# Edge-share window reads of the last node steps, placed one step further ahead on SyncE's queue

**Trace summary.** The page is one execution under the profiler, slowest core; times in us unless marked ns, Lnnn a source line. Parts: engine busy times, 40 slices in busy tenths (PEclk is TensorE's granted clock), DMA queues, the critical chain, the costliest instruction groups (busy, mean ns, idle before and its releaser), DMA issues.

```text
span 1115.7 us, 28133 instructions
## 1 busy us (share of the span) xinstructions
PE 1053.7 (94%) x6534; PEld 804.3 (72%) x6534; DVE 942.0 (84%) x3012; ACT 870.7 (78%) x2059; POOL 798.8 (72%) x794
## 2 busy tenths in 40 slices
PE   3689999999999999999999999999999999999971
PEld 2367777777777777777777777777777777777751
DVE  6568888988988988988888888888888889888872
ACT  0268888888888888888888888888888888887862
POOL 7777777777777777777777777777777777777200
PEclk9999999999999999999999999999999999999995
DMA  7268989999998999989999998999998999999760
GB/s 187 76 175 259 255 254 257 277 264 253 266 270 250 273 253 267 269 250 270 265 254 267 261 256 268 260 262 267 264 256 267 254 259 275 255 259 275 219 164 32
DMA packets 276571, 272.30 MB, mean 244 GB/s; under 512 B 35324, under 2 KB 201364, under 8 KB 276540
## 3 DMA queue, kind: packets, MB, share of 16 engines
q1 hardware_dynamic: 197594, 194.23, 61.5%
q0 software_dynamic: 25088, 51.43, 16.6%
q10 hardware_dynamic: 53858, 26.29, 8.3%
HBM read 194.34 MB, written 77.48 MB: 244 GB/s over the span
## 4 chain that ended last, share of the span: by engine, by line
PE 86%; DVE 4%; DMA 2%; ACT 2%; POOL 2%; issue 1%; SPq 1%; ACTq 0%; DVEq 0%; POOLq 0%
PE pZn L651 14%; PE pHn L639 14%; PE pHn L636 14%; PE pM L617 7%; PE pAU L626 7%; PE pXdH L611 7%; PE pXdH L613 7%; PE pXn L605 7%; PE pXs L596 4%; PE pXdH L596 4%; POOL xd L407 1%; DMA agw<-agu_d 1%; POOL xs L407 1%; DMA agu_d<-agu 1%; ACT on L764 1%
## 5 line engine op out<-in xcount | busy, mean ns | idle before, releaser
L407 POOL DMA_INDIRECT xs<-in_x_dram,gi x392 | 400.9, 1023 | 120.9 <-issue 119.1
L407 POOL DMA_INDIRECT xd<-in_x_dram,gi x392 | 393.9, 1005 | 119.5 <-issue 119.2
L764 ACT ACTIVATE on<-on,offset,rstd 128x128 f32<-128x128 f32 x784 | 322.7, 491 | 5.5 <-DVE offset L1059 5.4
L639 PEld LDWEIGHTS pHn<-lm,agw 128*128 128x128 f32 x1536 | 201.5, 191 | 93.0 <-issue 90.8
L651 PE MATMUL pZn<-u,hn 128*128 128x128 f32 x1568 | 208.3, 276 | 0.4 <-ACT hn L754 0.3
L639 PE MATMUL pHn<-lm,agw 128*128 128x128 f32 x1536 | 202.6, 275 | 0.6 <-DVE lm L1022 0.6
L636 PE MATMUL pHn<-xnT,u1a 128*128 128x512 f32 x384 | 196.6, 594 | 0.0
L651 PEld LDWEIGHTS pZn<-u,hn 128*128 128x128 f32 x1568 | 191.8, 193 | 1.1 <-ACT hn L754 1.1
L1041 DVE TENSOR_TENSOR on<-pZn,on 128x512 f32<-128x512 f32 x196 | 134.7, 687 | 54.6 <-PE pZn L651 51.0
L1045 DVE BATCH_NORM_STATS2 stats<-on 128x6 f32<-128x128 f32 x784 | 171.0, 281 | 6.7
L730 ACT ACTIVATE h<-h,b1c 128x512 f32<-128x512 f32 x98 | 70.8, 722 | 99.9 <-DVE h L1000 99.9
(11 more groups left out here) (105 smaller groups left out, 1179.4 us busy)
## 6 DMA issues: line engine op xcount, KB each, us to landing
agw<-agu_d SPq DMA_DIRECT2D x784, 64.5 KB
xn<-in_x_dram SPq DMA_DIRECT2D x98, 512.0 KB, 5.9
out_dram<-on SPq DMA_DIRECT2D x97, 512.0 KB
agu_d<-agu ACTq DMA_DIRECT2D x98, 258.0 KB
wb<-ws_d SPq DMA_DIRECT2D x98, 256.0 KB
mk<-mask_d SPq DMA_DIRECT2D x98, 128.0 KB
xs<-in_x_dram,gi POOLq DMA_INDIRECT x392
xd<-in_x_dram,gi POOLq DMA_INDIRECT x392
```

Of the source, the lines that this page charges most:

```text
L407: pool.indirect_dma_start(rows[:, u, j, :], None, x[:, :], bass.IndirectOffsetOnAxis(ap=gi[:, u, k, j:j + 1], axis=0)).then_inc(done, 16)
L639: last = nc.tensor.matmul(bk[:, :].rearrange("p (g j q) -> p j g q", j=G, q=P // G)[:, j], agw[:, u, b * G + j, 0:D], lm[:, b * G + j, :]. ...
L764: last = nc.scalar.activation(z, z, ACT.Identity, bias=offset[:, b, g:g + 1], scale=rstd[:, b, g:g + 1])
```

**Timings so far.**

| | before |
|---|---|
| median of 3 runs | 1115.15 us |
| profiled execution: its own time, its span | 1117.31 us, 1115.7 us |
| TensorE matmul busy | 1053.7 us (94%) |
| VectorE, ScalarE, GpSimd busy | 942.0 us (84%), 870.7 us (78%), 798.8 us (72%) |
| granted TensorE clock, mean of the span | 0.988 |
| chain of work that ended last | TensorE 86%, VectorE 4%, DMA 2%, ScalarE 2%, GpSimd 2% |
| HBM traffic | 244 GB/s over the span |

**Reference program.**

```python
msg_in = concatenate([h[src], h[dst], w[:, None]], axis=1)
msg = relu(msg_in @ W1 + b1) @ W2 + b2
agg = segment_max(msg, dst, num_segments=n)          # 0 where a node has no edge
upd_in = concatenate([h, agg], axis=1)
x = _layernorm(x + relu(upd_in @ U1 + c1) @ U2 + c2)
```

**Patch.** In the last iterations SyncE's program reads windows one node step earlier. Iteration 98 reads the windows of node steps 95 and 96, iteration 99 those of 97, iteration 100 none. Within an iteration windows still come before the node read, and the node read before the store.

```diff
             def iteration(i, u):
                 nxt, ahead, done = at(i, u, 1 - DELAY), at(i, u, 2 - DELAY), at(i, u, -DELAY - 1)
+                if isinstance(i, int) and R * i + u > STEPS:
+                    nxt = ahead
                 if real(*nxt):
                     if isinstance(i, int) and R * i + u == DELAY - 1:
                         sp.wait_ge(win_ok, 1)
                     window_loads(*nxt)
+                if isinstance(i, int) and R * i + u == STEPS:
+                    window_loads(*ahead)
                 if real(*ahead) and (not isinstance(i, int) or R * ahead[0] + ahead[1] > 1):
                     node_load(*ahead)
```

**Estimate beforehand.** TensorE bounds most of the span, SyncE's queue enters the chain in steps 94 to 97; step 97's slip of 7 to 8.7 us less 2.89 (4.2 to 5.8 later), plus 0 to 3 for clock: 1120.5 us, 1117.5 to 1124.

**Effect.** The edit cost 0.54% of the run time.

| | before | after |
|---|---|---|
| median | 1115.16 us (1114.87 to 1116.95, 4 runs) | 1121.76 us (1121.17 to 1123.5, 4 runs) |
| profiled execution: its own time, its span | 1117.31 us, 1115.7 us | 1121.28 us, 1119.7 us |
| granted TensorE clock, mean of the span | 0.988 | 0.987 |

The ratio after to before is 1.0054, with a 95% interval of 1.0039 to 1.0069: by this ratio the kernel got slower by 6.0 us (4.3 to 7.7). The medians lie 6.6 us apart.

The account below looks back on a forecast made before the run.

Parts of the forecast that it names:

- the slip: TensorE's transposes in the last node steps come later: about 6.6 us at step 96, 7 to 8.7 us at step 97.
- the clock's term: A longer TensorE idle stretch may bring the half clock, 0.50 in 1086 to 1090, one step forward: 0 to 3 us.
- The main cause: On SyncE's queue, step 96's node read waits behind eight more window reads: about 1.6 us register loads, 5.37 us issue.
- Reading step 97's windows a step earlier removes that wait: VectorE's first compare of step 97, at 1082.51 us, no longer waits 2.89 us for windows read too late.
- the case named as strongest on the other side: Node reads have unseen slack hiding their late arrival; only the 2.89 us wait goes: 1112.3 us; faster by over 0.2%: 0.06.

**Why the prediction was right, and which of its steps were not.**

The forecast was slower, 1120.5 us within 1117.5 to 1124; 1121.76 us was measured, against 1115.16 us before. The direction, the size and the place hold. One step had the wrong mechanism, and two terms were off in size, against each other: the slip was a little over its range and the clock's term under its own. That the figure came so near is in part luck.

**The main cause: the node reads of the last two steps stand behind window reads on SyncE's queue, and TensorE has to wait for them. Held.** The change moved window reads of edge shares ahead of node reads (rows of `x`, which TensorE transposes first in a step). The forecast was that step 96's node read goes out some 7 us later, and step 97's after its windows. Counted from ScalarE's store of the last edge shares, step 96's read moved from 5.67 to 12.80 us and step 97's from 13.64 to 23.29 us. TensorE then waited 6.17 and 1.76 us for node rows. With only these two reads put ahead of the windows again the kernel took 1115.35 us against 1116.65 us for the kernel before beside it (ratio 0.9985, 0.9974 to 0.9995): the order of the reads is the cause. That windows were read sooner is not: with only step 96's node read late, the windows of steps 96 and 97 left 0.26 and 1.56 us later than before, and the kernel still took 1119.61 us (ratio 1.0030).

**The slip of the transposes, foreseen as 6.6 us at step 96 and 7 to 8.7 us at step 97.** They measured 5.5 and 8.8 us. Step 96 was put too high because the rows of a node read landed sooner than assumed: 4.14 us from issue to the transposes (1071.34 to 1075.48) instead of 5.3. The 5.3 us were the time from issue to use in the kernel before, where the transposes did not wait for rows, and not the time that rows need to arrive. At step 97 that was made up by SyncE: its register load ahead of the windows of step 97 took 2.31 us, where the 1.6 us gap that the forecast went by held one of 0.30, and the node read left 23.29 us after the store of the last edge shares, not 21 to 22 (1081 to 1082 on the clock of the trace before). The two waits do not add up: with step 96's read in time and only step 97's late, the kernel still took 1121.37 us, with one wait of 8.32 us. So step 97's read sets the end in the changed kernel. Step 96's read alone late costs 3.4 us by its ratio, which must not be put on top.

**"Reading step 97's windows a step earlier removes that wait", the 2.89 us that VectorE's first compare of step 97 waited. The wait went, but not for this reason, and here the step failed.** The windows of step 97 left SyncE 17.31 us after the store of the last edge shares, before 17.95: 0.64 us sooner, not a step. The compare found them there because VectorE came to it late itself, 26.39 us after that store, and before it had been ready for it at 19.62. With both node reads in time the same compare waited 3.69 us, and the windows left at 18.21 us. With only step 97's node read late it waited 0.99 us, and TensorE 8.32 us for that read. So no order tried here won it without a longer wait elsewhere, and the case named as strongest on the other side, 1112.3 us with this wait gone, did not come: SyncE's own issuing is the limit there, and not the two window buffers, as the one for step 97 was free 3.6 us before SyncE came to it in the run with both reads in time (1069.64 and 1073.24 us). Two steps' windows held it from 1057.14 to 1071.30 us, 7.1 us for each, and the node read and the store add 0.43 and 0.47 us, while a node step alone took 7.5 us (1071.43 to 1078.90 before). The Trainium skill, "DMA: Bandwidth & Descriptors", section "Issuing engines are not separate DMA queues", says that the time a sequencer needs to initiate a DMA is usually small relative to the DMA itself. For one read the trace agrees: before the change SyncE was busy 0.35 us with a window read, and the first four windows of step 97 had landed 2.95 us after the last of them was issued. In a row it adds up: issuing a step's eight windows took 7.1 us after the change, with the 16 DMA engines busy only 0.29 of 1062 to 1068 us. For the subtraction the wrong reason did not matter: the 2.89 us were slack in the way of the slip, whoever fills it.

**Half clock, allowed as 0 to 3 us more.** It came in the waits, 0.50 granted (1.2 of 2.4 GHz) in 1074 to 1078 us and 0.57 in 1086 to 1090, but the last step, which before ran at 0.50 from 1086 to 1090, now ran at 1.00 (1090 to 1094). From the transposes of step 97 to the next residual it cost 1.26 us (2.86 against 1.60 without the wait for windows, and 1.59 at full clock when TensorE was kept busy through the waits); from that residual to the last store the trace is 1.71 us shorter (16.01 against 17.72; 16.00 to 16.01 in every kernel with a late node read). How much of that the clock gave back was not isolated. The term came out near -0.45 us and not positive. With TensorE kept busy through both waits the clock was 1.00 from 1074 to 1098 us and the kernel still took 1121.85 us.

**The sum.** 8.77 us of slip at step 97, less 2.89 us of slack, plus 1.26, less 1.71, gives 5.43 us, the shift of the last store in the traces; the times give 6.0 us (4.3 to 7.7).

Not tried: issuing the node reads or the windows from another engine's queue, which would show whether the 2.89 us can be had.

**What to carry to other kernels.**

On an in-order queue, moving a transfer forward moves others back: list what it now stands ahead of, and ask of each how much time lay between its issue and its first use. Here the node reads were used 5.3 to 5.8 us after their issue and took 4.1 to 4.9 us where TensorE waited for them, so they had about 1 us to give, and they were moved back by 7.13 and 9.65 us. Before reordering a queue, add up its issue time per step; where this is about the step's length (here 8 us against 7.5), the order chooses who waits, and a transfer placed further ahead in the program need not leave sooner: the windows left 0.6 to 0.8 us sooner. And when two waits come from one queue, the later one can contain the earlier, as here, so they must not be added unseen.

**What the runs showed of the hardware that was not expected.**

The register load of four window starts on SyncE was not of constant length. The instructions of that line in the last steps (count: shortest, median, longest in ns), before, then in the run with only step 96's read late:

```profile
L347 SPq TENSOR_LOAD <-win_i x6: 297/583/1342, 1057.6 to 1081.1; - x6
```

```profile
L347 SPq TENSOR_LOAD <-win_i x6: 298/588/2959, 1057.2 to 1081.2; - x6
```

It took 2.31 us in the changed kernel behind a node read and a store, but 0.30 us behind the same two in the kernel before (at 1066.72). Between window reads of one row it took 0.30 or 0.87 us. What lengthens it was not isolated; a wait for the window buffer it was not in the changed kernel, where the last product with the old windows ended at 1069.31 us and the load began at 1072.34. The granted clock also fell and came back within one node step: in the changed kernel it was 0.50 in 1074 to 1078 us, behind TensorE's idle 6.17 us, and 1.00 again in 1082 to 1086 us, behind a stretch in which TensorE was busy 4.00 us of 4.

```profile
1078.00:1082.00 4.00, 4.00 (x25) 3.49 (x25) 3.40 (x14) 1.56 (x5) 0.00 (x0) 0.83 0.27 67
1082.00:1086.00 4.00, 1.96 (x10) 0.97 (x8) 3.74 (x14) 3.07 (x7) 0.00 (x0) 1.00 0.74 220
```
